# Routed experts with their tokens stationary, their gated rows turned through DRAM, and ten small matmuls near the start

## The diff under test

An expert's ups hold 128 tokens stationary and stream the 352 weight columns of the gate and then of the up, for each of the five tiles. The gated rows then have tokens on the partitions. SyncE writes them to DRAM in a spread order and reads them back, VectorE turns them in 32x32 blocks, and ScalarE and VectorE split them, three steps (tiles) behind the gating. The last expert's tiles 3 and 4 are turned by TensorE. The up weights now have two buffers and `g` one; the downs of an expert run one expert behind, a tile after each up tile. The inner columns go to the chunks in 32-column groups, in the same way for the down weights, which are loaded in pieces of 32 rows. Close to the program's start, four and later six small matmuls of ones on ones write to a bank that is free.

```diff
+        UP_SIZE = 4 * KD * I
+        UP_STEP = UP_SIZE + 2 * KD * CAP
+        g_t = area_a[:, UP_SIZE:UP_STEP].rearrange("p (h k n) -> p h k n", h=2, k=KD)
...
+            def load_expert_down(e, c):
+                q = NJ + e * NC + c
+                after(sp, s_wd, downs_landed(e, c - 1) if c else downs_landed(e - 1, NC - 1))
+                sp.wait_ge(s_dl, q - 1)
+                for k in range(CH[c] // 32):
+                    low = k * NC * 32 + c * 32
+                    sp.dma_start(raw_d[32 * k:32 * k + 32, q % 2], w_dn[e, low:low + 32, :]).then_inc(s_wd, 16)
...
+            def store_gated(e, t):
+                u = e * CT + t
+                sp.wait_ge(s_mul3, u + 1)
+                after(sp, s_ast, 64 * u)
+                spread = a_rows[u].rearrange("(q i) (x d) -> x i q d", q=4, x=4)
+                for x in range(4):
+                    sp.dma_start(spread[x], gated3[32 * x:32 * x + 32, t % 3].rearrange("i (q d) -> i q d", q=4)
+                                 ).then_inc(s_ast, 16)
+            def load_gated(e, t):
+                u = e * CT + t
+                sp.wait_ge(s_ast, 64 * (u + 1))
+                after(sp, s_ain, 16 * u)
+                after(sp, s_t4, u - CT + 1)
+                sp.dma_start(a_in[:, t], a_rows[u]).then_inc(s_ain, 16)
...
+            for e in range(E):
+                for t in range(CT if e < E - 1 else 3):
+                    store_gated(e, t)
+                    if t == 0 and e > 0:
+                        if e + 1 < E:
+                            load_expert_up(e + 1, 1)
+                        load_expert_down(e, 1)
+                    if t == 1:
+                        load_expert_down(e, 2)
+                    if t == 2 and e + 1 < E:
+                        load_expert_up(e + 1, 2)
+                    if t == 3 and e + 2 < E:
+                        load_expert_up(e + 2, 0)
+                    if t == 4 and e + 1 < E:
+                        load_expert_down(e + 1, 0)
+                    if e or t:
+                        load_gated(*stepped(e, t, 1))
+            load_gated(E - 1, 2)
...
+            def silu_gated(e, t):
+                u = e * CT + t
+                after(act, s_g3, u + 1)
+                after(act, s_ast, 64 * (u - 1))
+                act.activation(gated3[:, t % 3, 0:I], ps[:, 0, 0:I], ACT.Silu).then_inc(s_sl3, 1)
+            def hi_a(e, t):
+                after(act, s_t4, e * CT + t + 1)
+                after(act, s_u3, e * CT + t + 2)
...
+            def times_up(e, t):
+                u = e * CT + t
+                after(dve, s_sl3, u + 1)
+                after(dve, s_u3, u + 1)
+                dve.tensor_tensor(gated3[:, t % 3, 0:I], gated3[:, t % 3, 0:I], ps[:, 1, 0:I], ALU.mult).then_inc(s_mul3, 1)
...
+            def turn_a(e, t):
+                u = e * CT + t
+                after(dve, s_ain, 16 * (u + 1))
+                after(dve, s_al3, u)
+                dve.transpose(ps[:, 7, 0:AW], a_in[:, t]).then_inc(s_t4, 1)
+            def lo_a(e, t):
+                after(dve, s_ah3, e * CT + t + 1)
+                copy_lo(a_turned(t, LO), turned_a(), a_turned(t, HI), s_al3)
...
+            def dve_tile(e, t, first, last, sums):
+                if t == 0:
+                    for v in sums:
+                        weighted(*v)
+                if last and t > 1:
+                    lo_a(*stepped(e, t, 3))
+                elif not (first and t < 4):
+                    lo_a(*stepped(e, t, 4))
+                if last and t == 1:
+                    turn_a(e - 1, 3)
+                if last and t == 4:
+                    turn_a(e, 2)
+                if t >= 3 and not last:
+                    turn_g(e + 1, t - 3)
+                if t < 3 and not first:
+                    turn_g(e, t + 2)
+                if t > 0:
+                    for v in sums:
+                        weighted(*v)
+                if t >= 3 and not last:
+                    lo_g(e + 1, t - 3)
+                if t < 3 and not first:
+                    lo_g(e, t + 2)
+                if t % 2 == 0 and not last:
+                    lo_expert_up(e + 1, t // 2)
+                if t == 1:
+                    lo_expert_down(e, 0)
+                if t == 3:
+                    lo_expert_down(e, 1)
+                    lo_expert_down(e, 2)
+                if last and t == 1:
+                    lo_a(e - 1, 3)
+                if last and t >= 3:
+                    times_up_by_chunk(t)
+                else:
+                    times_up(e, t)
+                if last and 0 < t < 4:
+                    turn_a(*stepped(e, t, 2))
+                elif not last and not (first and t < 3) or last and t == 0:
+                    turn_a(*stepped(e, t, 3))
...
+            def raise_clock(count):
+                for n in range(count):
+                    pe.matmul(ps[:, 2, 0:64], ones[:, :], ones[:, 0:64], start=True, stop=True)
+            pe.wait_ge(s_const, 2)
+            raise_clock(4)
...
+            raise_clock(6)
             for n in range(2):
                 turn_ctx(n)
             pe.wait_ge(s_val1, 2)
...
-            def up_unit(e, u):
-                h, c = u // NC, u % NC
-                v, m, t0, t1 = e * 6 + u, CH[c], HALF[h][0], HALF[h][1]
-                n = (t1 - t0) * P
-                after(pe, s_tl3, e * CT + t1)
+            def up_tile(e, t):
+                u = e * CT + t
+                after(pe, s_tl3, u + 1)
+                if t == 0:
+                    after(pe, s_ul, (NJ + (e + 1) * NC) * 2)
                 for g, read, signal in ((0, s_sl3, s_g3), (1, s_mul3, s_u3)):
-                    after(pe, s_ul, (NJ + e * NC + c) * 2 + g + 1)
-                    after(pe, read, v)
+                    after(pe, read, u + (read is s_mul3 and isinstance(e, int) and (e, t) == (E - 1, CT - 1)))
                     i = 0
-                    for w, a in PASSES:
+                    for a, w in PASSES:
                         for k in range(KD):
-                            mm = pe.matmul(ps[0:m, g, 0:n], up_w[:, c, g, w, k, 0:m],
-                                           g_t[:, e % 2, a, k, t0 * P:t1 * P],
+                            low = (e % 2) * UP_STEP + (g * 2 + w) * KD * I + k * I
+                            mm = pe.matmul(ps[:, g, 0:I], g_t[:, a, k, t * P:(t + 1) * P], area_a[:, bass.ds(low, I)],
                                            start=(i == 0), stop=(i == 3 * KD - 1))
                             i += 1
                     mm.then_inc(signal, 1)
-            def down_part(e, t, chunks):
-                h = 0 if t < HALF[0][1] else 1
-                after(pe, s_al3, e * 6 + h * NC + chunks[-1] + 1)
-                after(pe, s_dl, NJ + (e + 1) * NC)
-                for a, w in PASSES:
-                    for c in chunks:
-                        mm = pe.matmul(ps[:, 2 + t % 4, :], a3_t[:, c, a, t * P:(t + 1) * P],
-                                       dn_w[:, e % 2, c, w, :], start=(a == LO and c == 0),
-                                       stop=(a == HI and w == HI and c == NC - 1))
-                return mm
-            def down_unit(e, t):
+            def down_tile(e, t):
                 if isinstance(e, int) and (e, t) == (0, 0):
                     pe.wait_ge(s_zero, 3)
+                after(pe, s_al3, e * CT + t + 1)
                 after(pe, s_y3, e * CT + (t == 4))
-                down_part(e, t, range(NC)).then_inc(s_d3, 1)
+                if t == 0:
+                    after(pe, s_dl, NJ + (e + 1) * NC)
+                i = 0
+                for a, w in PASSES:
+                    for c in range(NC):
+                        mm = pe.matmul(ps[:, 2 + t % 4, :], a3_t[:, t, c, a, :], dn_w[:, e % 2, c, w, :],
+                                       start=(i == 0), stop=(i == 3 * NC - 1))
+                        i += 1
+                mm.then_inc(s_d3, 1)
+            def turn_gated(t):
+                pe.wait_ge(s_mul3, (E - 1) * CT + 3 + 2 * (t - 2))
+                if t == 4:
+                    pe.wait_ge(s_al3, SLOTS - 1)
+                for c in range(NC):
+                    mm = pe.transpose(ps[:, 6, c * P:(c + 1) * P], gated3[:, 2, c * P:(c + 1) * P], ident[:, :])
+                mm.then_inc(s_t5, 1)
...
+            for t in range(CT):
+                up_tile(0, t)
+            for t in range(CT):
+                up_tile(1, t)
+                down_tile(0, t)
+            with pe.Fori(2, E - 1) as e:
+                for t in range(CT):
+                    up_tile(e, t)
+                    down_tile(e - 1, t)
+            last = E - 1
+            up_tile(last, 0)
+            down_tile(last - 1, 0)
+            down_tile(last - 1, 1)
+            up_tile(last, 1)
+            down_tile(last - 1, 2)
+            down_tile(last - 1, 3)
+            up_tile(last, 2)
+            down_tile(last - 1, 4)
+            up_tile(last, 3)
+            down_tile(last, 0)
+            turn_gated(3)
```

(147 more changed lines are left out.)

135 lines of the change are left out of this document (59 added, 76 removed).

## The computation

```python
x = x + xattn(layernorm(x), token_ids, ctx, ctx, ctx)      # each token goes to one of 4 context experts
x = x + routed(layernorm(x)) + shared(layernorm(x))        # T = 2048 tokens of d = 512

# routed: 8 experts, top 2, capacity C = 640, inner width I = 352
gate_up = einsum('ecd,edm->ecm', buf, w_up_gate)           # buf: 8 x 640 x 512, w_up_gate: 8 x 512 x 704
gate, up = split(gate_up, [352], axis=-1)
h = silu(gate) * up
out_buf = einsum('eci,eid->ecd', h, w_down)                # w_down: 8 x 352 x 512
```

## Baseline

| | before |
|---|---|
| median of 3 runs | 774.36 us (774.12 to 776.56) |
| profiled execution, time | 777.04 us |
| profiled execution, span | 775.3 us |
| TensorE matmuls | 763.6 us, 98% of the span |
| VectorE | 511.3 us, 66% |
| ScalarE | 228.3 us, 29% |
| VectorE in 560 to 600 us | 26.06 us of 40 |
| DMA engines in 560 to 600 us | mean busy share 0.59 |
| the chain that ended last | TensorE 97% |
| landings, median | rows<-g_rows 5.1 us, w_up_gate 3.8 us, w_down 4.2 us |

### One profiled run, no edit

One profiled execution on the slowest core, in us unless ns is written; L12 is line 12 of the kernel. 1 busy time (PEld: TensorE's weight loads), 2 busy tenths in 40 slices (PEclk: granted clock), 3 DMA queues, 4 the chain that ended last, 5 costly groups with the idle time before them and its releaser, 6 DMA issues.

```text
span 775.3 us, 12752 instructions
## 1 busy us (share of the span) xinstructions
PE 763.6 (98%) x3875; PEld 654.6 (84%) x3876; DVE 511.3 (66%) x930; ACT 228.3 (29%) x423; POOL 266.2 (34%) x344
## 2 busy tenths in 40 slices
PE   6999999999999999999999999999999999999997
PEld 6788888886888888888888888889999999999996
DVE  5888899984446776745545545787666666757632
ACT  2422333332122311212212122334343433433411
POOL 4665543300071000243433000176355353453432
PEclk9999999999999999999999999999999999999999
DMA  6235652770010101199998110256765755756422
GB/s 234 80 130 182 178 150 89 220 208 18 24 38 12 41 0 42 44 252 243 250 266 225 41 35 5 91 204 221 231 193 168 218 171 162 218 161 207 130 71 79
DMA packets 99185, 107.20 MB, mean 138 GB/s; under 512 B 20462, under 2 KB 76782, under 8 KB 99152
## 3 DMA queue, kind: packets, MB, share of 16 engines
q0 software_dynamic: 18896, 57.72, 23.7%
q1 hardware_dynamic: 80256, 49.07, 22.5%
HBM read 75.16 MB, written 35.28 MB: 142 GB/s over the span
## 4 chain that ended last, share of the span: by engine, by line
PE 97%; DVE 1%; DMA 1%; POOL 0%; issue 0%; ACT 0%; SPq 0%; POOLq 0%; ACTq 0%
PE ps L1422 31%; PE ps L1535 22%; PE ps L1453 15%; PE ps L1350 13%; PE ps L1548 10%; PE ps L1338 2%; PE ps L1464 1%; PE ps L1319 1%; DMA acc<-in_ctx 1%; DVE area_a L844 1%; PE ps L1480 0%; PE ps L1329 0%; POOL out_x L594 0%; PE ps L1473 0%; DVE rows L918 0%
## 5 line engine op out<-in xcount | busy, mean ns | idle before, releaser
L1422 PE MATMUL ps<-area_b,area_a 128*128 128x512 f32 x1032 | 241.5, 390 | 0.0
L1422 PEld LDWEIGHTS ps<-area_b,area_a 128*128 128x128 f32 x1032 | 193.4, 188 | 40.6 <-issue 0.3
L1535 PE MATMUL ps<-area_a 128*128 (+5 forms) x1152 | 173.7, 308 | 0.0
L1535 PEld LDWEIGHTS ps<-area_a 128*128 128x128 f32 (+1 forms) x1152 | 168.2, 180 | 5.5
L1453 PE MATMUL ps<-area_a 128*128 128x512 f32 x528 | 127.0, 389 | 0.0
L1453 PEld LDWEIGHTS ps<-area_a 128*128 128x128 f32 x528 | 99.0, 188 | 21.0 <-DVE area_a L844 0.4
L1350 PE MATMUL ps<-area_a,area_b 128*128 x456 | 115.2, 401 | 0.6 <-DVE area_b L844 0.5
L1049 DVE TENSOR_TENSOR acc<-acc,ps 128x512 f32<-128x512 f32 x176 | 115.0, 682 | 0.0
L1081 DVE TENSOR_TENSOR gated<-gated,ps 128x512 f32<-128x512 f32 x44 | 30.2, 687 | 119.5 <-PE ps L1422 119.4
L1350 PEld LDWEIGHTS ps<-area_a,area_b 128*128 128x128 f32 x456 | 82.6, 188 | 18.4 <-issue 1.9
L570 POOL DMA_INDIRECT rows<-xh_rows,pos x40 | 42.3, 1058 | 134.4 <-DVE ve L1192 86.0
(11 more groups left out here) (167 smaller groups left out, 700.6 us busy)
## 6 DMA issues: line engine op xcount, KB each, us to landing
g_rows<-rows SPq DMA_DIRECT2D x160, 64.0 KB
rows<-g_rows POOLq DMA_DIRECT2D x40, 256.0 KB, 5.1
raw_u<-in_L_ffn_w_up_gate SPq DMA_DIRECT2D x32, 256.0 KB, 3.8
raw_u<-n_L_ffn_shared_w_up_gate SPq DMA_DIRECT2D x22, 256.0 KB, 3.4
acc<-in_ctx SPq DMA_DIRECT2D x4, 1024.0 KB, 9.5
acc<-xh_rows SPq DMA_DIRECT2D x4, 1024.0 KB, 6.2
raw_d<-in_L_ffn_w_down SPq DMA_DIRECT2D x16, 256.0 KB, 4.2
acc<-xh_rows SPq DMA_DIRECT2D x12, 256.0 KB, 4.5
```

The source lines that it names most:

```text
L1422: mm = pe.matmul(ps[:, g, :], weights[:, g, w, k, :], h2_t[:, b, m, k, :], start=(i == 0), stop=(i == 3 * KD - 1))
L1535: mm = pe.matmul(ps[0:m, g, 0:n], up_w[:, c, g, w, k, 0:m], g_t[:, e % 2, a, k, t0 * P:t1 * P], start=(i == 0), stop=(i == 3 * KD - 1))
```

## Expected

TensorE was taken to bound the kernel, alone in the experts' stage. From 774.4 us, less 14.2 for the ups and 1.5 at the start, plus 0.8 in the last expert: 759.5 us, range 755.5 to 767.0 us.

## Timing with the edit

New time over old: 0.994, so faster.

The changed kernel takes 770.43 us (median of 17 runs, 767.14 to 773.66) against 774.52 us before (17 runs, 773.49 to 777.27): ratio 0.994, 95% interval 0.9928 to 0.9953. It is faster by 0.6%, where the forecast was 1.9%, and its runs are spread over 6.5 us.

A forecast was written before the change was run, and what follows sets the result against it.

The forecast's parts named there:

- the gain counted for the start: Program start: ten extra matmuls may bring TensorE's quicker pace forward, about 2 to 3 us; even odds, counted as 1.5 us.
- the matmul arithmetic: Experts' ups on TensorE: 120 matmuls of 352 columns replace 144, saving 1.8 us for each expert, 14.2 us for eight.
- VectorE keeps up: Experts' stage: VectorE turns five more tiles for each expert, off the path, going from 65% busy to about 83%.
- the DRAM round trip ... I expect it hidden: Gated rows between ups and downs: three steps of about 5.9 us against landings of 4 to 6 us, so no cost.
- The forecast's way to a slower kernel: Experts' stage: TensorE held half a microsecond at 40 steps, 20 us in all, about 779 us; slower by over 0.3%: 0.11.
- a step as 5.9 us everywhere: Experts' stage: each of the three steps allowed for the DRAM round trip was taken as about 5.9 us.
- 0.8 us was forecast for the last expert: Last expert: six transposes and two short dependencies added to the path, about 0.8 us.

## Looking back

### Why the direction was right and the size wrong

The kernel became 4.1 us faster (774.52 to 770.43 us), where 14.9 us were forecast, and 770.43 us lies outside the range of 755.5 to 767.0 us. The main cause is the trip of the gated rows through DRAM: without it the kernel took 761.2 us, a ratio of 0.981 to the kernel before, or 14.4 us less. So the other terms of the forecast came out together about right, in part by luck: the matmuls gave more than was counted, a stop at the start of the experts' stage that was not counted took some of it, and the gain counted for the start was not found in the times.

**Right: the matmul arithmetic.** The forecast was that 120 up matmuls of 352 columns in place of 144 of 256 and 384 save 1.8 us for each expert. In the profile after, a 352-column matmul takes 158 ns (161 forecast), and one expert in the steady stretch 29.20 us against 31.43 us: 2.2 us for each, 17.8 us for eight. Also right was that VectorE keeps up: it was forecast at 83% of the experts' stage and was busy 73 to 78% of it.

**Wrong: "the DRAM round trip ... I expect it hidden".** This is the step that failed: a term put at nothing that cost 9.8 us. The forecast compared the trip's own landings with the three steps that it has, and that part is true: with the trip's transfers made as before but neither ScalarE nor VectorE waiting for them the kernel still took 772.6 us. What the forecast left out is what the trip does to the other transfers and to the requests behind it in SyncE's queue. It adds 15 MB (107.2 to 122.2 MB in the whole kernel) to a stage whose DMA engines were already busy 0.59 of the time; in 560 to 600 us their share is 0.88. With the trip left out the kernel was 9.8 us faster by the ratios, and its runs were spread over 0.8 us instead of 6.5. With all its instructions and waits kept and a sixteenth of its bytes it took 763.9 us, so 7.7 of the 9.8 us go with the bytes. The other 2.1 us are within the intervals of the two runs; in the traces the kernel with a sixteenth of the bytes loses them where expert 0 gives way to expert 1 (a stop of 2.38 us and a slow up tile of 5.64 us behind it, against 1.47 and 4.12 us without the trip).

Writing whole rows of 1,536 bytes in place of pieces of 384 changed nothing (771.6 us), so it is the bytes and not the number of the stores' packets. The forecast's way to a slower kernel (late landings, many small packets and a VectorE near its limit hold TensorE half a microsecond at each of 40 steps, 779 us) had the late landings right. The packets and VectorE had no part, and the stops came as a few of 0.3 to 3.3 us and not at every step.

**How the bytes reach TensorE.** ScalarE waited 1.4 us in all for landings of weights in the experts' stage before, 30.3 us after, 0.7 us without the trip. It takes the high parts in program order, ahead of the next silu; a late weight chunk therefore holds up VectorE's low parts and the gate that TensorE needs: ahead of the first stop ScalarE waited 4.51 us for a chunk of the down weights.

In the steady stretch the weights were late mostly because they were asked for late. They stand in SyncE's queue behind the stores of the gated rows, whose issue takes 1.8 us a tile, and SyncE waits 38.6 us in all for those stores to land (17.0 us with a sixteenth of the bytes). From 560 us on, a weight request left SyncE 2.8 us behind the product whose store stands before it, 1.9 us with a sixteenth of the bytes and 0.5 us without the trip, and from its issue two pieces of up weights took 4.7 us to land, against 4.4 us without the trip. Where expert 0 gives way to expert 1 both show: the late chunk of down weights was requested 10.5 us into the experts' stage and was there 4.7 us later, against 8.5 and 2.9 us without the trip. How much each way costs is not shown: no run sends the same bytes through another queue.

GpSimd's chain (store the output rows, wait for the landing, gather those of the next expert, wait, store) is the second way. It led to the stop at 600 us: the stores landed late, so the gathers and the load of the next rows of `g` behind them came late, and VectorE waited for these rows. A gather lands in 5.3 us, against 4.6 us without the trip (and 3.5 us in the kernel before, so not all of the growth is the trip's). Leaving the gathers out, with the trip in place, took the kernel to 762.4 us, removed the stop at 600 us and shortened the tail from 7.5 to 4.2 us. Whether the two savings, 9.8 and 9.1 us, overlap was not measured; it is likely, as with either one left out (DMA share 0.67 and 0.80) the trace has no stop of TensorE in the steady stretch that the other could still remove.

The Trainium skill (DMA: Bandwidth & Descriptors, "Queues, rings and completion order") says that SyncE's and ScalarE's queues are rings on the same 16 DMA engines and that an engine goes round between the queues it has work for. The traces agree: transfers left out of SyncE's queue shortened the gathers in GpSimd's (5.3 to 4.6 us; with a sixteenth of the bytes only to 5.2 us, but the stores of output rows then landed in 3.2 us against 4.4 to 4.6 us in the kernels with the trip's full bytes), and gathers left out of GpSimd's halved the waits for weights that SyncE requests (30.3 to 15.5 us). The same page ("Specifications") gives 512 bytes as the least transfer size for the full rate; here going from 384 to 1,536 bytes made no difference that can be measured, and the measurement decides.

**Missing: the passage from expert 0 to expert 1.** The forecast took a step as 5.9 us everywhere. Expert 0 has no downs between its ups, so its steps are 3.8 us, while weights, rows and splits for expert 1 need as long as ever. TensorE stopped for 1.4 and 2.4 us there, and the granted clock then fell to 0.53 (the 1.2 GHz level), which made one up tile 1.7 us longer. Part of this is the trip's: without it there is one stop and no fall of the clock. Two weight requests moved ahead of the stores halved these stops, but a new one of 2.0 us came behind them, and the time did not fall (772.0 us). Even without the trip that stop of 1.5 us stays.

**The start.** The forecast gave even odds to a quicker pace from the ten small matmuls, worth 2 to 3 us. In the traces it came in five of seven executions (the context stage then began 2.3 to 3.8 us earlier than the 29.0 and 29.4 us without them) and hardly in two (0.4 to 0.8 us). In the times it is not seen: without the ten matmuls 770.5 us, with them 770.4 us, and a difference of 1 to 2 us could hide in that comparison, by the intervals of the two. The Trainium skill (TensorE: Matmul & The Clock Gate, "What's actually happening") says that the observation of TensorE's activity runs freely and does not start with the kernel, so that the point of rise varies by 500 ns to either side. Here the quicker pace came between 9 and 12 us in five executions and near 18 us in two that start with the same code, which is far more than that, and the granted-clock column reads 1.00 on both sides of it. So what decides it stays open.

**The end.** 0.8 us was forecast for the last expert. The turns by TensorE cost about what was counted, but the tail behind the last matmul grew from 6.2 to 7.5 us, as the last gathers of output rows were issued late (748.88 to 755.16 us) and the five stores, from 759.68 us on, had to wait for them. Without the trip the tail was 6.3 us.

### What to carry to other kernels

A trip through DRAM that leaves enough time for its own landings is not free: add its bytes to the DMA share of the stage, and look at which other transfers end a wait there. From 0.6 to 0.9 of the engines' time, weights that had cost 1.4 us of waits cost 30 us, and the trip alone took 9.8 us of a sound 18 us gain on TensorE. Look too at what stands behind the trip in its queue: a queue that waits for a store to land sends the requests behind it late. And a pipeline's distances, counted in steps, have to be measured in the shortest step, here the first expert's 3.8 us and not the steady 5.8 us.

### What the runs showed of the hardware that was not expected

- TensorE's pace in the first 18 us is about half of the later one (6 to 7 matmuls in a microsecond against 10 to 12), while the granted-clock column reads 1.00 throughout; in the kernel before, a weight load of an early table took 333 ns there against 188 ns later. A slowing in the experts' stage does show in the column (0.53).
- The clock fell after TensorE's 2.4 us stop near 540 us in some executions (the changed kernel's, and with a sixteenth of the bytes) and not in others with the same stop (without the ten matmuls, and without the gathers). In the kernel with whole rows in the stores it did not fall after a stop of 2.42 us and did after one of 2.51 us.
- The kernels with loaded DMA engines also had the more widely spread times: 6.5 us between the fastest and the slowest of 17 runs with the trip (5.4 us of 10 without the ten matmuls), but 3.8 us of 17 runs of the kernel before, 0.8 us of 4 runs without the trip, and 1.4 us of 4 with a sixteenth of its bytes. A range grows with the number of runs, so only 6.5 against 3.8 us compares like with like.
